# Latent stage of a four-layer kernel: dense products moved within the lead, the conditional's arms swapped, table and square placed in the arm; one output product of the first stage placed behind its conditional

## The chip, the cores and the metric

One Trainium2 chip, eight of its cores. The batch of 32 is split over them, four sequences a core, and every core runs the same program on its own data. The metric is device time in microseconds (us) of the slowest core. Each core has TensorE (PE; PEld is its weight load), VectorE (DVE), ScalarE (ACT), GpSimd (POOL) and SyncE (SP), each with an instruction queue of its own; they meet only at semaphores and at the barriers between stages. ps_... names are PSUM tensors.

## What is computed

Four layers over x (32 x 56 x 256) and a context (32 x 1500 x 256), cut to what matters here:

```python
x = L0(x, ctx)      # cross attention, 32 query heads over 8 KV heads, mask, output product, residual, layernorm
x = L1(x, ctx)      # RWKV block: layernorm, token shift, five mixes, a recurrence over time, feed-forward part
x = L2(ctx, x)      # below; x are the 56 latents of a sequence
x = L3(x, ctx)      # an RWKV block like L1

def L2(ctx, latents):
    h = concatenate([ctx, latents], axis=1)                    # 1500 + 56 keys
    q = (latents @ q_w + q_b)                                  # 16 heads of 16
    kmat, v = split(h @ kv_w + kv_b)
    attn = einsum('bkhd,bnhd->bhkn', q, kmat) / 16
    attn = where(full_mask, attn, -inf)                        # mask_BxS2 for the context, ones for the latents
    out = (softmax(attn) @ v) @ out_w + out_b + latents
    out = rmsnorm(out, postnorm_w)
    return gelu(out @ w1 + b1) @ w2 + b2 + latents
```

## The kernel before

Everything is float32 in these stages. The stages follow one another, each a block of its own whose five instruction streams end in a drain and a barrier: the first attention (its barrier is L988), the first RWKV block (tensors b_...; L1180), the latent attention (L2515; c_..., l_..., f_...), the MLP (L2589; m_...), the second RWKV block (d_...).

*First stage.* TensorE reads a flag and runs its steps in one of two arms, `If(plain)` and `Else` (L849 to L854), which differ in whether a mask is added; `pe_stage(...)` issues a step. The data of this case takes the first of the two in the queue, so TensorE jumps over the other at its end. The last of the FRONT_UNITS inside the steps is the output product of the last pair of sequences (L809), after which VectorE adds the result to x_nat (L965). ScalarE and TensorE also make keys for the latent stage (L228, L235) here and early in the next block. `room` waits for the bank that a unit uses to be read.

*Which arm.* The mask of L2 lets attention see only positions that it marks, and in the data of this case these lie in the last quarter of the context (375 of 1500). The latent stage has two versions. From the mask, in the first RWKV block, VectorE makes a flag that says whether only the last quarter of the context positions is active (`masks`, `choice`; L1714 to L1738). In `latent_attention` (L2483 to L2565) each of the five engines reads it by a value load and branches with `with eng.If(only_last)` (L2506): `last_quarter` stands first, `every_quarter` in the `Else`. The data of this case takes `last_quarter`.

*The common lead of the latent stage.* VectorE adds out_b to x_nat and writes y_nat. TensorE transposes x_nat; ScalarE copies it to x_t; TensorE makes the query products (L2536). Meanwhile SyncE issues the loads of the weights of the last block (`to_load`, L164) and GpSimd clears semaphores. Then comes the branch.

*`last_quarter`* (L2235 to L2480). TensorE: the latents' key products (L2439, banks LAT_K), then, once ScalarE has evacuated these into kt (L2457), the latents' value products (L2448, bank LAT_V), then `all_bodies`: bodies b = -1 to 4 of NV = 4 steps s. In a step TensorE issues

- `rows`: scores for the next batch, two per step, each two products of 32 rows by 112 columns of weights and 431 columns (L2289). Eight (two chunks, four banks) make a batch;
- `turn`: transposes of the current batch's probabilities (L2305; the 56-row tile of odd batches is done by products with the identity, L2303);
- the pieces of the batch before: `weigh` (L2321) multiplies transposed probabilities with v, the wide products of L2350 spread the reciprocals of the sums, and in step 2 of every second batch the output product (L2340) is made.

VectorE takes each score bank in one pass that masks it and finds the row maximum (L2401), copies half of the transposes (L2410), and does the reciprocals (L2394), o_two (L2419) and the addition into y_nat (L2425). Before the loop it makes the queries (L2465, four operations) and adds the value bias for the latents (L2468). ScalarE does the exponential (L2383), the other transposes' copies (L2374) and o_raw (L2367). A `turn` waits for the exponential of its rows.

*The MLP* (L2568 to L2670). ScalarE brings the Sqrt table (`bring_table`, L142), squares y_nat in two pieces with row sums (L2641), takes the root (L2645), brings the Gelu table, and evacuates the transposed and normed y (L2651). TensorE issues three `keep_clock` products of 512 columns into an unused bank (`keep_clock`, L145 to L149: products whose result nobody reads), waits for `normed`, transposes (L2618), and makes the products of both layers (L2627, L2609).

## Time and profile before

| | us |
| --- | --- |
| median of 3 runs | 447.09 (446.9 to 447.75) |
| the profiled execution | 446.7 |
| its span, slowest core (core 0) | 444.9 |
| spans of the eight cores | 439.7 to 444.9 |
| TensorE busy, core 0 | 402.1 (90%) |
| VectorE busy | 244.4 (55%) |
| ScalarE busy | 199.2 (45%) |
| GpSimd busy | 69.8 (16%) |
| mean granted TensorE clock, die 0 / die 1 | 0.899 / 0.904 |

The span runs from the first to the last instruction of a core; the profiled execution's own time holds 1.8 us more, which lie around the span. The shares are means over stages with different limits. In core 0 the latent stage's block lies between about 272 and 357 us, the MLP between 357 and 379. The granted clock is that of TensorE, as a share of full speed: 1.00 is 2.4 GHz and 0.50 is 1.2 GHz.

### The profile page before, as it was taken

The page shows a single profiled execution, that of the slowest core. Times are in us where ns is not written, and L with a number is a line of the kernel's source. Part 1 is how long each engine was busy: PE and PEld are TensorE (multiplying, and loading weights), DVE is VectorE, ACT ScalarE, POOL GpSimd, SP SyncE. Part 2 cuts the span into 40 slices and gives each one's busy share as a digit, 9 for nine tenths or more (in the row PEclk, how much of TensorE's full clock was granted, in tenths as well). Part 3 has the DMA queues.
Part 4 walks back from the last instruction along what each step waited for, and adds up shares of the span by engine and source line. Part 5 has one row for each costly group of instructions (what it writes and reads, how often), then busy time and mean ns, then how long its engine had stood idle before and what let it go on. Part 6 is the DMA issues. An engine that isn't in the chain of part 4 may idle for free. (4 is left out here: it accounts for less than half of the span.)

```text
span 444.9 us, 7406 instructions; the slowest of 8 cores (439.7 to 444.9 us)
## 1 busy us (share of the span) xinstructions
PE 402.1 (90%) x2717; PEld 241.8 (54%) x2717; DVE 244.4 (55%) x547; ACT 199.2 (45%) x343; POOL 69.8 (16%) x100
## 2 busy tenths in 40 slices
PE   8869899999999999987999897799999789799783
PEld 4313344344434544334689776456666555699651
DVE  3556766777779788315649553534334200569441
ACT  2722455865686566883431132634433153340120
POOL 7232301500130000001006211100000010107201
PEclk9978689999999999998999999855558989999887
DMA  7977788076036000004982002700000000000000
GB/s 180 321 190 137 203 217 262 0 163 180 1 78 131 1 2 0 1 1 134 302 295 66 0 0 63 237 1 0 1 1 0 5 4 0 0 3 2 0 0 22
DMA packets 17974, 35.68 MB, mean 80 GB/s; under 512 B 5268, under 2 KB 10532, under 8 KB 17671
## 3 DMA queue, kind: packets, MB, share of 16 engines
q1 hardware_dynamic: 17930, 35.11, 28.8%
q8 instruction: 26, 0.43, 0.4%
q14 instruction: 18, 0.15, 0.1%
HBM read 29.52 MB, written 5.57 MB: 79 GB/s over the span
## 5 line engine op out<-in xcount | busy, mean ns | idle before, releaser
L910 DVE TENSOR_REDUCE part_max<-ps_a 128x1 f32<-128x500 f32 x168 | 104.2, 671 | 33.6 <-PE ps_a L762 32.1
L868 ACT ACTIVATE probs<-ps_a 128x896 f32<-128x896 f32 x96 | 82.6, 912 | 32.4 <-PE ps_a L718 32.3
L762 PE MATMUL ps_a<-ks,q 96*128 96x500 bf16 (+1 forms) x192 | 58.3, 405 | 6.1 <-issue 2.6
L718 PE MATMUL ps_a<-q,ks 99*128 99x448 bf16 x192 | 46.1, 359 | 3.0 <-ACT probs L868 2.8
L738 PE MATMUL ps_a<-probs,vp 128*32 128x224 f32 (+1 forms) x768 | 46.3, 359 | 0.2 <-ACT probs L868 0.2
L762 PEld LDWEIGHTS ps_a<-ks,q 96*128 96x128 bf16 (+1 forms) x192 | 16.1, 101 | 37.7 <-DVE part_max L910 15.0
L738 PEld LDWEIGHTS ps_a<-probs,vp 128*32 128x32 f32 (+1 forms) x768 | 20.0, 109 | 23.4 <-issue 16.2
L718 PEld LDWEIGHTS ps_a<-q,ks 99*128 99x128 bf16 x192 | 17.2, 100 | 27.0 <-issue 8.7
L2401 DVE CUSTOM_DVE_ANT_0 f_masked<-ps_c,l_mp 112x431 f32<-112x431 f32 x32 | 17.9, 604 | 24.6 <-PE ps_c L2289 24.6
L2305 PEld LDWEIGHTS ps_c<-ident,f_probs 112*125 112x125 f32 (+1 forms) x112 | 20.3, 264 | 15.0 <-issue 12.5
L376 PE MATMUL ps_a<-ctx_t,wkv 128*128 128x500 f32 x48 | 25.9, 666 | 0.0
L2305 PE MATMUL ps_c<-ident,f_probs 112*125 112x112 f32 (+1 forms) x112 | 24.3, 382 | 1.4 <-ACT f_probs L2383 1.4
L2289 PE MATMUL ps_c<-l_kt,f_q_two 32*112 32x431 f32 x64 | 23.4, 830 | 0.8 <-DVE f_neg_max L2401 0.8
L2374 ACT ACTIVATE f_probs_t<-ps_c 125x448 f32<-125x448 f32 (+1 forms) x16 | 8.6, 539 | 33.4 <-PE ps_c L2305 28.8
L2383 ACT ACTIVATE f_probs<-f_masked,f_neg_max 112x431 f32<-112x431 f32 x32 | 20.5, 643 | 3.8 <-DVE f_neg_max L2401 3.8
L382 ACT ACTIVATE kv_t<-ps_a,bkv 128x500 f32<-128x500 f32 x12 | 8.1, 675 | 24.6 <-PE ps_a L376 24.6
L398 POOL TENSOR_TENSOR k_rest<-kv_t,k_piece 64x500 f32<-64x500 f32 (+1 forms) x6 | 10.6, 1759 | 47.6 <-ACT k_piece L388 47.6
L2410 DVE COPY f_probs_t<-ps_c 125x448 f32<-125x448 f32 (+1 forms) x16 | 10.0, 623 | 14.1 <-PE ps_c L2305 10.7
L142 ACT ACT_TABLE_LOAD x11 | 14.1, 1283 | 6.7 <-PEq L2515 5.8
L980 POOL TENSOR_TENSOR o_n<-o_raw,den_inv 128x224 f32<-128x224 f32 (+1 forms) x5 | 2.8, 566 | 87.5 <-DVE den_inv L956 67.5
L1821 POOL TENSOR_TENSOR b_rs<-b_rt,b_state 128x224 f32<-128x224 f32 x16 | 10.5, 658 | 27.2 <-DVE b_state L1648 26.5
L376 PEld LDWEIGHTS ps_a<-ctx_t,wkv 128*128 128x128 f32 x48 | 9.5, 214 | 9.0 <-issue 7.7
(319 smaller groups left out, 636.8 us busy)
## 6 DMA issues: line engine op xcount, KB each, us to landing
ctx_t<-in_ctx_t SPq DMA_DIRECT2D x3, 1500.0 KB, 12.3
ks<-k_scr SPq DMA_DIRECT2D x14, 281.2 KB, 5.0
k_scr<-k_piece SPq DMA_DIRECT2D x4, 562.5 KB, 4.7
kept_mlp_w<-in_mlp_w SPq DMA_DIRECT2D x2, 1024.0 KB, 9.6
ctx_t<-in_ctx_t SPq DMA_DIRECT2D x3, 500.0 KB, 7.1
l_kt<-in_mask SPq DMA_DIRECT2D x2, 750.0 KB, 10.3
k_scr<-k_piece SPq DMA_DIRECT2D x4, 375.0 KB, 6.0
l_context<-in_ctx_t SPq DMA_DIRECT2D x4, 375.0 KB, 8.1
```

The lines of the kernel that those rows point to most:

```text
L142: act.activation(warm[:, 1:2], warm[:, 0:1], func).then_inc(done, 1)
L376: mm = pe.matmul(ps[:, bank, 0:SC], wkv[:, k], ctx_t[n % 2][:, k, chunk(c)], start=(k == 0), stop=(k == KC - 1))
L398: eng.tensor_tensor(k_rest[:, at], kv_t[n % 2][0:KD, at], k_piece[:, 0, at], ALU.subtract).then_inc(rest_done, 1)
L718: mm = pe.matmul(out, ks[par][:, 2 * p + j, at], q[b][:, p, j * PW:(j + 1) * PW], start=True, stop=not with_mask)
L738: mm = pe.matmul(ps[32 * c:32 * c + 32, ACC, 0:QW], lhs, probs[unit % PROBS][0:rows, j, h], start=(t == 0 and half == 0), stop=(t == NT - ...
L762: mm = pe.matmul(out, q[n][0:SROWS, half, first:last], ks[n % 2][0:SROWS, 2 * half + j, chunk(c)], start=True, stop=not with_mask)
L868: act.activation(probs[unit % PROBS][0:n].rearrange("p h j n -> p h (j n)"), ps[0:n, bank:bank + 2, 0:PW], ACT.Exp).then_inc(probs_done, 1)
L910: dve.tensor_reduce(part_max[:, i, c:c + 1], ps[:, bank, 0:SC], AX_X, ALU.max).then_inc(row_read, 1)
L2289: pe.matmul(ps[0:2 * L, ROW[u % 4], 0:TF], q_two[own, k, n].rearrange("p h l -> p (h l)"), kt[own, n, k], start=True, stop=True).then_inc( ...
L2305: mm = pe.transpose(to, probs[par][:, 4 * k + i, at], ident[0:2 * L, 0:2 * L])
L2383: act.activation(probs[1 - par][:, u], masked[:, u % 4], ACT.Exp, scale=-1.0, bias=neg_max[1 - par][:, u:u + 1], accum_out=row_sum[1 - par ...
L2401: dve.tensor_tensor_reduce(out=masked[:, u % 4], in0=ps[0:2 * L, ROW[u % 4], 0:TF], in1=keys.mp[b + 1][:], scale=1.0, scalar=-NEG_BIG, op0 ...
```

## The change

1. *The flag.* One value instead of two: `flag` is the maximum of the early positions' activity ("more"), and one small VectorE operation with its wait goes; the copy to integers is of one element. The three mask buffers move to an allocation that lives longer.
2. *The arms.* `every_quarter` stands in the `If`, `last_quarter` in the `Else`. So the engines jump at the entry and fall through at the end, where before they fell in and jumped at the end.
3. *The latents' keys.* L2439's products move ahead of the branch, into the common lead.
4. *The latents' values.* L2448's products are split by pair of sequences (`latent_values`) and stand in body -1 behind the rows of steps 0 and 1. Behind the rows of steps 2 and 3 stand two `keep_clock` products of 224 columns each. VectorE's value sum moves behind its eighth pass of body -1, and TensorE's first wide products wait for it.
5. *The output bias.* y_nat = x_nat + out_b moves on VectorE from ahead of the branch to behind the queries (`base`).
6. *Table and square.* The Sqrt table and the square of the first piece of y_nat move to the end of ScalarE's arm (`first_square`); the MLP keeps the square of the second piece, the root and the rest. The buffers y_square and sum_sq are allocated outside of both.
7. *The MLP's keep-clock products:* one of 512 and one of 256 columns instead of three of 512.
8. *First stage.* The output product of the last pair leaves the steps and stands behind the conditional, for both arms (`output`).

```diff
@@ -801,14 +801,8 @@
...
                             keys.keys(pe, ps[:, 0, 0:SQ], 0, 0)
-                    elif kind == "out":
-                        pe.wait_ge(norm_done, 2 * (n + 1))
-                        for g in range(G):
-                            if n == PAIRS - 1 and g == G // 2:
-                                pe.wait_ge(norm_done, 2 * (n + 1) + 1)
-                            mm = pe.matmul(ps[:, bank, 0:E], o_n[:, n, g].rearrange("p r l -> p (r l)"), wo[:, g],
-                                           start=(g == 0), stop=(g == G - 1))
-                        mm.then_inc(out_mm, 1)
+                    elif kind == "out" and n < PAIRS - 1:
+                        output(pe, n, bank)
@@ -843,6 +837,16 @@
...
+        def output(pe, n, bank):
+            pe.wait_ge(norm_done, 2 * (n + 1))
+            for g in range(G):
+                if n == PAIRS - 1 and g == G // 2:
+                    pe.wait_ge(norm_done, 2 * (n + 1) + 1)
+                mm = pe.matmul(ps[:, bank, 0:E], o_n[:, n, g].rearrange("p r l -> p (r l)"), wo[:, g],
+                               start=(g == 0), stop=(g == G - 1))
+            mm.then_inc(out_mm, 1)
@@ -852,6 +856,8 @@
...
                     pe_stage(pe, s, True)
+            room(pe, len(FRONT_UNITS) - 1)
+            output(pe, PAIRS - 1, front_bank(len(FRONT_UNITS) - 1))
@@ -1727,12 +1733,9 @@
...
                     dve.wait_ge(keys.masks, 5)
-                    dve.tensor_reduce(keys.path[:, 0:1], keys.early_active[:], AX_X, ALU.max).then_inc(keys.masks, 1)
+                    dve.tensor_reduce(keys.path[:], keys.early_active[:], AX_X, ALU.max).then_inc(keys.masks, 1)
                     dve.wait_ge(keys.masks, 6)
-                    dve.tensor_scalar(keys.path[:, 1:2], keys.path[:, 0:1], -1.0, 1.0, ALU.mult, ALU.add)\
-                       .then_inc(keys.masks, 1)
-                    dve.wait_ge(keys.masks, 7)
-                    dve.tensor_copy(keys.flags[:], keys.path[:]).then_inc(keys.masks, 1)
+                    dve.tensor_copy(keys.flag[:], keys.path[:]).then_inc(keys.masks, 1)
@@ -2207,8 +2210,11 @@
...
             all_bodies(act, act_body)
+            act.wait_ge(y_done, 3)
+            first_square(act)
         def on_vector(dve):
+            base(dve)
@@ -2288,6 +2293,16 @@
...
                           kt[own, n, k], start=True, stop=True).then_inc(row_mm, 1)
+            def latent_values(g):
+                for k in range(KC):
+                    for r in range(2):
+                        t0 = (2 * g + r) * L
+                        mm = pe.matmul(ps[HALF * r:HALF * r + HALF, LAT_V, g * E:(g + 1) * E], x_t[:, k, t0:t0 + HALF],
+                                       keys.kv_w[:, k, E:2 * E], start=(k == 0), stop=(k == KC - 1),
+                                       skip_group_check=True)
+                mm.then_inc(lat_v_mm, 1)
@@ -2328,6 +2343,10 @@
...
                     rows(b + 1, 2 * s + 1)
+                if b == -1 and s < PAIRS:
+                    latent_values(s)
+                elif b == -1:
+                    keep_clock(pe, ps[:, ACC, 0:T], ident[:], x_t[:, 0, 0:T], 2)
@@ -2344,6 +2363,8 @@
...
                         pe.wait_ge(o_done, b - 1)
+                    else:
+                        pe.wait_ge(lat_v_read, 1)
@@ -2402,6 +2423,11 @@
...
                             accum_out=neg_max[1 - par][:, u:u + 1]).then_inc(row_read, 1)
+                if b == -1 and s == NV - 1:
+                    dve.wait_ge(lat_v_mm, PAIRS)
+                    dve.tensor_tensor(v_lat[:], ps[:, LAT_V, :].rearrange("p (g e) -> p g e", g=PAIRS),
+                                      keys.v_b[:].unsqueeze(1).to_broadcast([P, PAIRS, E]), ALU.add)\
+                       .then_inc(lat_v_read, 1)
@@ -2433,22 +2459,8 @@
...
         def on_tensor(pe):
-            pe.wait_ge(copied, KC)
-            for m in range(KC):
-                for k in range(KC):
-                    mm = pe.matmul(ps[:, LAT_K[m], 0:T], keys.kv_w[:, k, m * P:(m + 1) * P], x_t[:, k, 0:T],
-                                   start=(k == 0), stop=(k == KC - 1))
-                mm.then_inc(lat_k_mm, 1)
...
             pe.wait_ge(lat_k_read, KC)
-            for g in range(PAIRS):
-                for k in range(KC):
-                    for r in range(2):
-                        t0 = (2 * g + r) * L
-                        mm = pe.matmul(ps[HALF * r:HALF * r + HALF, LAT_V, g * E:(g + 1) * E], x_t[:, k, t0:t0 + HALF],
-                                       keys.kv_w[:, k, E:2 * E], start=(k == 0), stop=(k == KC - 1),
-                                       skip_group_check=True)
-            mm.then_inc(lat_v_mm, 1)
@@ -2457,16 +2469,16 @@
...
             all_bodies(act, act_body)
+            act.wait_ge(y_done, 1)
+            first_square(act)
...
             for m in range(KC):
-                dve.wait_ge(q_made_mm, m + 1)
+                dve.wait_ge(made, m + 1)
...
                                       q_b[:, m:m + 1], q_sel[:, h:h + 1], ALU.add, ALU.mult).then_inc(q_two_made, 1)
-            dve.wait_ge(lat_v_mm, 1)
-            dve.tensor_tensor(v_lat[:], ps[:, LAT_V, :].rearrange("p (g e) -> p g e", g=PAIRS),
-                              keys.v_b[:].unsqueeze(1).to_broadcast([P, PAIRS, E]), ALU.add).then_inc(lat_v_read, 1)
+            base(dve)
@@ -2494,36 +2509,49 @@
...
         ps = ctx.enter_context(nc.psum_tensor("ps_c", [P, 8, 512], F32))
-        x_padded, turned, copied, made, y_based = [sem("0_" + n) for n in "x_padded turned copied made y_based".split()]
+        x_padded, turned, copied, made, lat_k_mm, y_based, table, squared = [
+            sem("0_" + n) for n in "x_padded turned copied made lat_k_mm y_based table squared".split()]
+        def base(dve):
+            dve.wait_ge(inputs.loaded, inputs.count)
+            dve.tensor_tensor(y_nat[:], x_nat[:], out_b[:].unsqueeze(1).to_broadcast([P, PAIRS, E]),
+                              ALU.add).then_inc(y_based, 1)
+        def first_square(act):
+            bring_table(act, warm, ACT.Sqrt, table)
+            square(act, 0).then_inc(squared, 1)
         common = len(sems)
-        last = last_quarter(nc, y_nat, a, (ident, q_b, x_t, q_sel, out_w2, made, copied, y_based, ps), keys, sems, held)
-        every = every_quarter(nc, y_nat, a, (ident, q_b, x_t, out_w, head_scale, odd_mask, made, ps), keys,
-                              sems[common:], sems, held)
-        def either(eng, only_last, which):
-            with eng.If(only_last):
+        last = last_quarter(nc, y_nat, a, (ident, q_w, q_b, x_t, q_sel, out_w2, made, lat_k_mm, base, first_square, ps),
+                            keys, sems, held)
+        every = every_quarter(nc, y_nat, a, (ident, q_b, x_t, out_w, head_scale, odd_mask, made, base, first_square, ps),
+                              keys, sems[common:], sems, held)
+        def choice(eng):
+            return eng.value_load(keys.flag[0:1, 0:1], min_val=0, max_val=1)
+        def either(eng, more, which):
+            with eng.If(more):
+                every[which](eng)
+            with eng.Else():
                 last[which](eng)
-            with eng.Else():
-                every[which](eng)
-        def choice(eng):
-            return eng.value_load(keys.flags[0:1, 1:2], min_val=0, max_val=1)
@@ -2536,36 +2564,37 @@
...
                     mm.then_inc(made, 1)
-                either(pe, only_last, 1)
+                for m in range(KC):
+                    for k in range(KC):
+                        mm = pe.matmul(ps[:, LAT_K[m], 0:T], keys.kv_w[:, k, m * P:(m + 1) * P], x_t[:, k, 0:T],
+                                       start=(k == 0), stop=(k == KC - 1))
+                    mm.then_inc(lat_k_mm, 1)
+                either(pe, more, 1)
...
             def _(dve):
-                only_last = choice(dve)
-                dve.wait_ge(inputs.loaded, inputs.count)
-                dve.tensor_tensor(y_nat[:], x_nat[:], out_b[:].unsqueeze(1).to_broadcast([P, PAIRS, E]),
-                                  ALU.add).then_inc(y_based, 1)
-                either(dve, only_last, 3)
+                either(dve, choice(dve), 3)
...
-def mlp(nc, x_nat, y_nat, ident, warm, inputs, held, old):
+def mlp(nc, x_nat, y_nat, ident, warm, square, sum_sq, inputs, held, old):
@@ -2611,7 +2638,8 @@
...
-                keep_clock(pe, ps[:, 7, 0:FF // 2], ident[:], w1[:, 0, 0:FF // 2], 3)
+                keep_clock(pe, ps[:, 7, 0:FF // 2], ident[:], w1[:, 0, 0:FF // 2], 1)
+                keep_clock(pe, ps[:, 7, 0:FF // 4], ident[:], w1[:, 0, 0:FF // 4], 1)
@@ -2634,14 +2662,10 @@
...
             def _(act):
-                bring_table(act, warm, ACT.Sqrt, table)
-                for g in range(PAIRS):
-                    if g >= 2:
-                        act.wait_ge(squared, g - 1)
-                    act.activation(square[:, g % 2], y_nat[:, g], ACT.Square,
-                                   accum_out=sum_sq[:, g:g + 1]).then_inc(squared, 1)
+                for g in range(1, PAIRS):
+                    square(act, g).then_inc(squared, 1)
                 act.wait_ge(preset, 2)
-                act.wait_ge(squared, PAIRS)
+                act.wait_ge(squared, PAIRS - 1)
```

## Rows read from the trace of the kernel before

**Rows 1.** Stretches, core 0: us; busy PE, PEld, DVE, ACT, POOL; clock; DMA; GB/s.
```profile
276.00:280.00 4.00, 3.37 (x23) 2.88 (x23) 1.77 (x4) 0.90 (x2) 2.83 (x2) 1.00 0.97 277
284.00:288.00 4.00, 2.98 (x14) 1.39 (x12) 3.47 (x14) 4.00 (x14) 0.00 (x0) 0.85 0.66 229
288.00:320.00 32.00, 32.00 (x187) 19.59 (x188) 12.81 (x38) 12.84 (x36) 0.80 (x2) 0.50 0.00 1
```

**Rows 2.** Timeline of core 0's lead: start, us, engine, line, operation, [idle <-releaser].
```profile
276.18 1.77 DVE L2465 TENSOR_SCALAR f_q_two<-ps_c,kept_c_q_b,kept_q_sel 128x224 f32<-128x224 f32 x4 [1.39 <-PE ps_c L2536]
...
276.74 1.68 PE L2439 MATMUL ps_c<-c_x_t,kept_c_kv_w 128*128 128x224 f32 x8
...
279.04 1.95 PE L2448 MATMUL ps_c<-kept_c_kv_w,c_x_t 128*64 128x256 f32 x16 [0.63 <-ACT l_kt L2457]
...
280.92 0.99 PE L2289 MATMUL ps_c<-l_kt,f_q_two 32*112 32x431 f32 x8
...
282.05 0.61 DVE L2401 CUSTOM_DVE_ANT_0 f_masked<-ps_c,l_mp 112x431 f32<-112x431 f32 x1 [0.33 <-PE ps_c L2289]
...
282.59 0.60 DVE L2401 CUSTOM_DVE_ANT_0 f_masked<-ps_c,l_mp 112x431 f32<-112x431 f32 x1
282.70 0.66 ACT L2383 ACTIVATE f_probs<-f_masked,f_neg_max 112x431 f32<-112x431 f32 x1 [3.81 <-DVE f_neg_max L2401]
...
282.72 3.61 PE L2289 MATMUL ps_c<-l_kt,f_q_two 32*112 32x431 f32 x12 [0.81 <-DVE f_neg_max L2401]
...
287.96 1.18 PE L2305 MATMUL ps_c<-ident,f_probs 112*125 112x112 f32 x4 [1.02 <-ACT f_probs L2383]
```

**Rows 3.** The same view, TensorE of core 6, steps of the loop.
```profile
323.74 0.98 PE L2289 MATMUL ps_c<-l_kt,f_q_two 32*112 32x431 f32 x4
...
326.67 0.98 PE L2289 MATMUL ps_c<-l_kt,f_q_two 32*112 32x431 f32 x4
327.58 1.12 PE L2305 MATMUL ps_c<-ident,f_probs 112*125 112x112 f32 x8
...
329.15 0.98 PE L2289 MATMUL ps_c<-l_kt,f_q_two 32*112 32x431 f32 x4
...
333.37 0.98 PE L2289 MATMUL ps_c<-l_kt,f_q_two 32*112 32x431 f32 x4
```

**Rows 4.** The same view, core 0, the stage's end, MLP, next stage's start.
```profile
353.95 0.42 DVE L2425 TENSOR_TENSOR y_nat<-ps_c,y_nat 120x256 f32<-120x256 f32 x1 [2.08 <-PE ps_c L2340]
...
357.26 1.28 ACT L142 ACT_TABLE_LOAD   x1 [5.82 <-PEq L2515]
...
359.65 0.29 ACT L2645 ACTIVATE m_rms<-m_sum_sq,m_eps 128x2 f32<-128x2 f32 x1
...
362.09 0.79 ACT L2651 ACTIVATE m_yt<-ps_m,kept_postnorm 128x224 f32<-128x224 f32 x2 [0.63 <-PE ps_m L2618]
...
379.18 0.75 DVE L1521 BATCH_NORM_STATS2 d_stats<-x_nat 128x6 f32<-128x256 f32 x2 [0.32 <-PEq L2589]
```

**Rows 5.** Branches of L2506: queue, count, min/median/max ns, first and last start.
```profile
L2506 DVEq COMPARE_BRANCH  x2: 56/56/57, 274.1 to 354.0; - x2
...
L2506 PEldq COMPARE_BRANCH  x2: 83/1788/3492, 275.2 to 351.9; - x2
```

**Rows 6.** The same view, VectorE's drain in the latent stage's barrier line.
```profile
L2515 DVEq DRAIN  x1: 59/59/59, 357.0 to 357.0; - x1
```

**Rows 7.** The same view, TensorE's branches in the first stage.
```profile
L849 PEldq COMPARE_BRANCH  x2: 88/1774/3459, 24.4 to 200.7; - x2
```

**Rows 8.** Timeline, TensorE of core 0, score products ten steps apart.
```profile
289.07 1.78 PE L2289 MATMUL ps_c<-l_kt,f_q_two 32*112 32x431 f32 x4
...
339.50 0.98 PE L2289 MATMUL ps_c<-l_kt,f_q_two 32*112 32x431 f32 x4
```

**Rows 9.** Timeline, core 0, end of the first stage, start of the next.
```profile
200.11 1.97 PE L809 MATMUL ps_a<-wo,o_n 128*128 128x256 f32 x8 [0.28 <-POOL o_n L980]
...
204.59 0.75 DVE L1521 BATCH_NORM_STATS2 b_stats<-x_nat 128x6 f32<-128x256 f32 x2 [2.05 <-PEq L988]
```

More of the change, by code:

```diff
@@ L198, in hold_contexts @@
                          for n in range(FIRST_BATCHES, B)]
+        self.mask_p, self.mask_b, self.mask_a = [
+            until.enter_context(nc.sbuf_tensor("l_" + n, [B * NQ, SQ], F32)) for n in ("mask_p", "mask_b", "mask_a")]
     def after_layer0(self, nc, ctx):
@@ L302, in layer0 @@
         FRONT, ACC = (4, 5, 6), 7
+        assert FRONT_UNITS[-1][3:5] == ("out", PAIRS - 1)
         Q_BANKS = (0, 1, 2, 3)
@@ L2228, in last_quarter @@
 def last_quarter(nc, y_nat, a, shared, keys, sems, hold):
-    ident, q_b, x_t, q_sel, out_w2, q_made_mm, copied, y_based, ps = shared
+    ident, q_w, q_b, x_t, q_sel, out_w2, made, lat_k_mm, base, first_square, ps = shared
     kt, v = keys.kt, keys.v
@@ L2480, in last_quarter, with latent_attention @@
         return on_sync, on_tensor, on_scalar, on_vector, on_gpsimd
-def latent_attention(nc, x_nat, y_nat, ident, inputs, keys, to_load, a, held, old):
+LAT_K, LAT_V = (4, 5), 6
+def latent_attention(nc, x_nat, y_nat, ident, warm, square, inputs, keys, to_load, a, held, old):
     sems = []
@@ L2517, in _ @@
             def _(sp):
-                only_last = choice(sp)
-                for more in to_load:
-                    more.load(sp)
+                more = choice(sp)
+                for inputs_ahead in to_load:
+                    inputs_ahead.load(sp)
                 clear(sp, old[1::2])
-                either(sp, only_last, 0)
+                either(sp, more, 0)
             @block.tensor
             def _(pe):
-                only_last = choice(pe)
+                more = choice(pe)
                 for k in range(KC):
@@ L2538, in _ @@
                     mm.then_inc(made, 1)
-                either(pe, only_last, 1)
+                for m in range(KC):
[4 more added lines that the diff above has]
+                either(pe, more, 1)
             @block.scalar
             def _(act):
-                only_last = choice(act)
+                more = choice(act)
                 for k in range(KC):
@@ L2548, in _ @@
                                    ACT.Copy).then_inc(copied, 1)
-                either(act, only_last, 2)
+                either(act, more, 2)
             @block.vector
             def _(dve):
-                only_last = choice(dve)
-                dve.wait_ge(inputs.loaded, inputs.count)
-                dve.tensor_tensor(y_nat[:], x_nat[:], out_b[:].unsqueeze(1).to_broadcast([P, PAIRS, E]),
-                                  ALU.add).then_inc(y_based, 1)
-                either(dve, only_last, 3)
+                either(dve, choice(dve), 3)
             @block.gpsimd
             def _(pool):
-                only_last = choice(pool)
+                more = choice(pool)
                 pool.memset(x_t[:, :, T:T + 8], 0.0).then_inc(x_padded, 1)
                 clear(pool, old[0::2])
-                either(pool, only_last, 4)
+                either(pool, more, 4)
     return sems
-def mlp(nc, x_nat, y_nat, ident, warm, inputs, held, old):
+def mlp(nc, x_nat, y_nat, ident, warm, square, sum_sq, inputs, held, old):
     with ExitStack() as ctx:
@@ L2575, in mlp @@
         eps = sb("eps", [P, 1])
-        square = sb("square", [P, 2, E])
-        sum_sq = sb("sum_sq", [P, PAIRS])
         rms = sb("rms", [P, PAIRS])
@@ L2832, in program, with square @@
         rest_d = inputs("rest_d_loaded", ["d" + n for n in RWKV_REST])
-        with nc.sbuf_tensor("y_nat", [P, PAIRS, E], F32) as y_nat:
-            used_c = latent_attention(nc, x_nat, y_nat, ident, for_latent, keys, (first_d, rest_d), a, h_c, used_b)
+        with nc.sbuf_tensor("y_nat", [P, PAIRS, E], F32) as y_nat, \
+                nc.sbuf_tensor("y_square", [P, PAIRS, E], F32) as y_square, \
+                nc.sbuf_tensor("sum_sq", [P, PAIRS], F32) as sum_sq:
+            def square(act, g):
+                return act.activation(y_square[:, g], y_nat[:, g], ACT.Square, accum_out=sum_sq[:, g:g + 1])
+            used_c = latent_attention(nc, x_nat, y_nat, ident, warm, square, for_latent, keys, (first_d, rest_d), a,
+                                      h_c, used_b)
             h_b.close()
-            used_m = mlp(nc, x_nat, y_nat, ident, warm, for_mlp, h_m, used_c)
+            used_m = mlp(nc, x_nat, y_nat, ident, warm, square, sum_sq, for_mlp, h_m, used_c)
             h_c.close()
```

14 lines of the change are left out of this document (5 added, 9 removed).

## Prediction

> **What bounds the kernel now.** I read the TensorE clock by stretch, then the timeline through the latent stage, then the views of the branch and barrier lines. Core 0 is the slowest core, and its profiled execution took 446.7 us (span 444.9), 0.4 under the median of 447.1. The reader is to see three things.
>
> First, the latent stage's loop runs for some 51 us at half clock. TensorE is at full clock (1.00, its 2.4 GHz) in the lead, at a mean of 0.85 from 284 to 288, and then at 0.50 (1.2 GHz) for the whole stretch 288 to 320, in which it has no idle time at all [rows 1]: a step is as long as its products take at half clock. What it did before the fall: the last dense products of the lead (L2448) ended at 280.99; then came only narrow ones of 32 rows (L2289), twelve records in 3.61 us, at the pace of VectorE's passes over them, and then four transposes [rows 2]. Core 6 runs the same loop with narrow products of 0.98 us, not 1.78, from 323.74 on, and keeps this through steps in which nothing but L2289, transposes and L2321 is issued [rows 3]: the steady loop does not lower the clock; the lead does.
>
> Second, after the last VectorE operation of the stage (353.95 to 354.37) nothing runs until 357.26, where the ordinary stage change, at 379.18, costs 0.32 [rows 4]. The other 2.57 are the jump out of the If arm: VectorE's branch stands at 354.0 and its drain at 357.0 [rows 5, 6], and TensorE's branch took 3492 ns. The same branches at the stage's entry, behind which the arm that runs comes first, took 56 and 83 ns [rows 5]. TensorE's jump out of the first stage took 3459 ns [rows 7].
>
> Third, the MLP opens on ScalarE: table, two squares, root, next table [rows 4].
>
> **The change, part by part.**
>
> *The clock in the loop.* L2448 (1.95 us [rows 2]) moves from ahead of the narrow products to between their first pairs, and four keep-clock products of 224 columns join the last two pairs. So dense products stand until the loop's first step. A row bears on each side: with narrow products alone the clock fell [rows 1, 2]; in core 6 the steady loop, with nothing dense added, kept it [rows 3]. I take it that the clock holds. Its worth: from L2289 at 289.07 to L2289 at 339.50 are ten steps, 50.43 us, at half clock [rows 8]. At full clock, from core 6: a plain step is 329.15 - 326.67 = 2.48, one with the wide products of L2350 326.67 - 323.74 = 2.93, the one with the output product 333.37 - 329.15 = 4.22 [rows 3]. The step whose turn is L2303 (16 products for 8) isn't there; I count it like a wide one. Six plain, three wide, one output: 14.88 + 8.79 + 4.22 = 27.89. Gain 22.5. ScalarE and VectorE keep up with this, since core 6 shows TensorE without idle time in it. Bounds: 0 if the clock falls as before, 22.5 if it never does.
>
> *The lead.* Entering the Else arm is now the taken jump, on every engine. VectorE branches at 274.1, is ready near 277.1 (3.0 [rows 5, 6]) and makes the queries in 1.77 [rows 2]: 278.9. TensorE's branch at 275.2 lets it go at 278.7, and until 278.42 it works off queued products (L2439, now ahead of the branch [rows 2]). The code fetch shares the DMA engines with the weights that SyncE loads, busy 0.97 from 276 to 280 [rows 1], so I take 279.2 for the first narrow product, where it was 280.92. The output bias add (some 0.7 for 512 columns, where a pass over 431 took 0.61 [rows 2]) follows the queries on VectorE and ends before the first score does: nothing. TensorE then has four pairs of at most 0.91 (a step's begin to its transposes, 327.58 - 326.67 [rows 3]), L2448's 1.95 and, ahead of the last pair, two keep-clock products (0.84, half of L2439's 1.68): the last pair is there at 279.2 + 3.64 + 1.95 + 0.84 = 285.6. VectorE's eighth pass began at 282.05 + 7 x 0.54 = 285.8 [rows 2]: the dense products eat the head start. But ScalarE no longer trails. An exponential starts 0.65 behind its pass and takes 0.66 (282.70), so the eighth ends near 285.8 + 1.4 = 287.2, and the turn that waited for it until 287.96 [rows 2] goes then: 0.8 gained, bounds 0 and 1.7 (the whole head start). Its four transposes then take 0.56 (half of 1.12 [rows 3]), not 1.1 (to 289.07): 0.5 more. The value sum (as long) now stands behind the eighth pass on VectorE, ahead of the first passes for the next batch; TensorE waits for these only two pairs later: nothing. The jumps of GpSimd and SyncE delay a bias add that is needed in the third batch, and nothing.
>
> *The exit.* The last arm falls through: 2.57 gone. ScalarE's root table (1.28 [rows 4]) and first square now follow its last copy, and end before the output product and VectorE's add do: hidden; uncovered they would cost 1.9. Bounds of the gain: 2.0 and 2.6.
>
> *The MLP.* From its start to the root was 359.65 - 357.26 = 2.39; without the table, and with one square of the two (at most (2.39 - 1.28) / 2 = 0.56 each), 0.6 is left: 1.8 gained. From the root to the evacuation at 362.09 was 2.44 [rows 4], of which root, table and warm-up take ScalarE some 1.9; the rest was TensorE with keep-clock products and transposes, now fewer: 0.5. Together 2.3, bounds 1.8 and 2.5.
>
> *The first stage.* The last output product (1.97 us from 200.11 [rows 9]) moves behind the jump. The branch then goes out once the key products are queued, about 198.1, so the output starts at 198.1 + 3.46 + 0.15 = 201.7, 1.6 later, and VectorE's add ends near 204.1; with 0.32 the next stage starts at 204.45, not at 204.59 [rows 9]: 0.1. TensorE's idle time there is split in two, so it may keep its clock for the next stage's keys: together I take 0.5, bounds -1 (a longer fetch) and +1.
>
> *The mask chain* loses a small VectorE operation and a wait beside other work, and buffers move: nothing.
>
> Sum: 0.5 + 1.3 + 22.5 + 2.6 + 2.3 = 29.2; 446.7 - 29.2 = 417.5, on the median's basis 418.
>
> The Trainium skill (Runtime: NRT & Kernel Launch, Instruction fetch mechanics) says that a taken branch out of the pages already fetched stalls until a DMA has brought its target. By that rule, and the trace agrees (3492 ns against 83 [rows 5]), a jump isn't removed but moved; were none of it covered at the entry, the exit's 2.6 would be given back.
>
> **The rivals.** (1) *The clock falls in the lead all the same*, in the slowest cores. For it: the jump leaves TensorE idle from 278.4, longer if the fetch waits on the weights. Then only 0.1 + 0.4 of the first stage, 0.8, 2.6 and 2.3 count, 6.2: 440.9. Against: 0.8 us of idle time with dense products on both sides, where the fall came after six without a dense one (280.99 to 287). The Trainium skill (TensorE: Matmul & The Clock Gate, HAM oscillation) puts the loss of the clock on idle gaps of TensorE; here it fell in a stretch with 2.98 of 4 us busy [rows 1]. By that rule alone narrow products would do no harm, the added ones no good, and this case would be the time.
> (2) *It holds in the lead and falls later on some cores.* The step with L2303 and narrow products was never seen at full clock. From there to the output product some 7.5 us would be lost, up to 14 from the first batch: 422 to 432.
> (3) *Slower:* the entry's fetch queues behind the weight loads. If that holds the first narrow product beyond 286, by more than the 4.9 that exit and MLP give, the kernel loses; for a fetch behind a whole load of some 7 us, with the clock falling sooner too, 448.5. Against: the weights have hardly begun at VectorE's branch.
> (4) *It doesn't do what it says:* the arms are laid out so that the exit still jumps, and the clock falls: 446 to 447.
>
> **How the numbers follow.** Chances: the forecast 0.64, (1) 0.12, (2) 0.19, (3) 0.03, (4) 0.02. The forecast's own range is 414 to 422: bounds of lead, exit and first stage (some 2 either way), and a fall of the clock in the last stage that may come elsewhere (2). The range takes in (2): 414 to 432. Faster by over 0.2% (about what a measurement of this kernel can tell from no change) 0.96, within 0.01, slower 0.03.
>
> **What would show it.** Right: clock 1.00 from 276 on, plain steps of 2.5 us, VectorE idle 0.3 at the MLP's start, an entry branch of 3.5 us on TensorE, its first narrow product near 279, the first stage's output product near 201.7. Wrong: 0.50 anywhere after 280, a first narrow product after 280.5, idle time of TensorE in the steps.

## The result, and the profile after

The changed kernel took 449.43 and 450.6 us in its two undisturbed executions; against the kernel before the ratio is 1.0061, with a 95% interval of 1.0032 to 1.0089: 0.6% slower, where 418 was forecast. In other executions of either kernel some cores, mostly a neighbouring pair, are granted a clock of 0.81 for some 160 us (so the median of all four executions was 462.75, with 477.94 the highest), and below "undisturbed" is said of an execution or a core without this.

The first view of the changed kernel is that of the cores: span and mean granted clock.

```profile
core 0: 448.8 us, clock 0.899
core 1: 415.7 us, clock 0.966
...
core 3: 419.5 us, clock 0.956
...
core 5: 418.5 us, clock 0.966
...
core 7: 446.0 us, clock 0.895
```

Six of eight cores have the forecast gain: spans of 414.4 to 419.5, where they had 439.7 to 444.9. Two have nothing of it, and the time is that of the slowest. The stretches of [rows 1] say the same, first of core 0, then of core 3:

```profile
276.00:280.00 4.00, 1.90 (x11) 1.55 (x9) 2.27 (x5) 0.90 (x2) 2.84 (x2) 1.00 0.92 295
284.00:288.00 4.00, 4.00 (x16) 1.22 (x12) 1.24 (x6) 1.91 (x7) 0.00 (x0) 0.50 0.65 228
288.00:320.00 32.00, 32.00 (x153) 17.89 (x152) 12.31 (x37) 12.66 (x36) 0.80 (x2) 0.50 0.00 1
```
```profile
288.00:320.00 32.00, 32.00 (x327) 20.60 (x328) 21.53 (x67) 23.14 (x65) 1.20 (x3) 1.00 0.10 36
```

Where core 3 and core 0 part is in the lead's timeline. The lines that answer to [rows 2], core 0 and then core 3 (L2569 are the latents' key products, L2294 the rows, L2302 the value products, L149 the keep-clock products, L2320 the transposes):

```profile
276.22 1.68 PE L2569 MATMUL ps_c<-c_x_t,kept_c_kv_w 128*128 128x224 f32 x8
281.86 0.98 PE L2294 MATMUL ps_c<-l_kt,f_q_two 32*112 32x431 f32 x4 [3.96 <-issue]
282.76 1.93 PE L2302 MATMUL ps_c<-kept_c_kv_w,c_x_t 128*64 128x256 f32 x8
284.63 1.78 PE L2294 MATMUL ps_c<-l_kt,f_q_two 32*112 32x431 f32 x4
...
298.91 1.78 PE L2294 MATMUL ps_c<-l_kt,f_q_two 32*112 32x431 f32 x4
```
```profile
279.68 1.68 PE L2569 MATMUL ps_c<-c_x_t,kept_c_kv_w 128*128 128x224 f32 x8
282.22 0.98 PE L2294 MATMUL ps_c<-l_kt,f_q_two 32*112 32x431 f32 x4 [0.87 <-DVE f_q_two L2479]
283.13 1.08 PE L2302 MATMUL ps_c<-kept_c_kv_w,c_x_t 128*64 128x256 f32 x8
...
288.85 1.02 PE L149 MATMUL ps_c<-c_x_t,ident 128*128 128x224 f32 x4
289.80 0.98 PE L2294 MATMUL ps_c<-l_kt,f_q_two 32*112 32x431 f32 x4
290.71 1.12 PE L2320 MATMUL ps_c<-ident,f_probs 112*125 112x112 f32 x8
291.76 0.98 PE L2294 MATMUL ps_c<-l_kt,f_q_two 32*112 32x431 f32 x4
```

In core 0 TensorE is idle for 3.96 us ahead of the first row product, in core 3 for 0.87. The next products of core 0 are at half clock, the dense ones too. The idle time is TensorE's jump into the Else arm. Its branch, in cores 0, 1, 5 and 7 (min/median/max ns, start):

```profile
L2538 PEldq COMPARE_BRANCH  x1: 6980/6980/6980, 274.7 to 274.7; - x1
L2538 PEldq COMPARE_BRANCH  x1: 4323/4323/4323, 273.3 to 273.3; - x1
L2538 PEldq COMPARE_BRANCH  x1: 5517/5517/5517, 275.8 to 275.8; - x1
L2538 PEldq COMPARE_BRANCH  x1: 5343/5343/5343, 279.1 to 279.1; - x1
```

In the other four it took 3.7 to 3.9 us. Exit and MLP, core 3, the lines for [rows 4]:

```profile
334.13 0.42 DVE L2451 TENSOR_TENSOR y_nat<-ps_c,y_nat 120x256 f32<-120x256 f32 x1 [2.08 <-PE ps_c L2359]
334.89 1.53 PE L149 MATMUL ps_m<-kept_mlp_w,ident 128*128 128x512 f32 x4 [0.79 <-PEq L2543]
335.47 0.30 ACT L2669 ACTIVATE m_rms<-sum_sq,m_eps 128x2 f32<-128x2 f32 x1
...
354.35 0.75 DVE L1527 BATCH_NORM_STATS2 d_stats<-x_nat 128x6 f32<-128x256 f32 x2 [0.32 <-PEq L2616]
```

From the end of the addition (334.55) to TensorE's restart are 0.34 us, and from there to the next stage 19.5 (354.35 - 334.89), where [rows 4] had 2.9 and 21.9. Core 0 has the same two figures.

What core 0 lost: from TensorE's restart in the latent stage (273.4, was 273.9) to the rows of the loop's second step 25.5 us (298.91 - 273.4), where before had 15.15 (289.07 - 273.92): 10.4 more, of which 1.5 are the later start of the rows and the rest is the lead at half clock, value and keep-clock products included. From there the loop took 65.2 to the last addition's end, as before (65.3), some 49 of it at half clock in both. Exit and MLP gave 5.0 back, and smaller parts ahead of the stage and behind the MLP 1.5: +3.9, and the spans are 448.8 and 444.9.

### The profile page after: what moved, and what is told of

Read it like the earlier page. It is cut to its first block and busy times, and to the rows that moved or that the text cites. A ratio compares the mean times of both kernels' runs of the same rounds, so it can differ in the third digit from the quotient of the medians.

```text
span 448.8 us, 7416 instructions; the slowest of 8 cores (414.4 to 448.8 us)
## 1 busy us (share of the span) xinstructions
PE 405.2 (90%) x2723; PEld 241.8 (54%) x2723; DVE 244.4 (54%) x546; ACT 199.8 (45%) x343; POOL 69.8 (16%) x100
## 5 line engine op out<-in xcount | busy, mean ns | idle before, releaser
L2294 PE MATMUL ps_c<-l_kt,f_q_two 32*112 32x431 f32 x64 | 26.9, 935 | 4.0 <-issue 4.0
L2320 PEld LDWEIGHTS ps_c<-ident,f_probs 112*125 112x125 f32 (+1 forms) x112 | 20.6, 269 | 14.4 <-issue 13.8
L2404 ACT ACTIVATE f_probs<-f_masked,f_neg_max 112x431 f32<-112x431 f32 x32 | 20.5, 645 | 11.8 <-DVE f_neg_max L2422 11.8
L2320 PE MATMUL ps_c<-ident,f_probs 112*125 112x112 f32 (+1 forms) x112 | 24.5, 386 | 0.4 <-ACT f_probs L2404 0.4
```

What stands on the lines that cost most here:

```text
L2294: pe.matmul(ps[0:2 * L, ROW[u % 4], 0:TF], q_two[own, k, n].rearrange("p h l -> p (h l)"), kt[own, n, k], start=True, stop=True).then_inc( ...
L2320: mm = pe.transpose(to, probs[par][:, 4 * k + i, at], ident[0:2 * L, 0:2 * L])
L2404: act.activation(probs[1 - par][:, u], masked[:, u % 4], ACT.Exp, scale=-1.0, bias=neg_max[1 - par][:, u:u + 1], accum_out=row_sum[1 - par ...
```

## The experiments

Theory A: TensorE's entry jump fetches its code behind the weight loads that SyncE issues at the same time (L164); where that takes long, TensorE stands idle with no dense product at hand, and the clock falls for the lead and the loop. Rivals: B, the fetch is long for another reason; C, the narrow products or chance decide, not the idle time.

**e1_hold.** The loads wait until the first row product is done.

```diff
-                for inputs_ahead in to_load:
-                    inputs_ahead.load(sp)
                 clear(sp, old[1::2])
-                either(sp, more, 0)
+                with sp.If(more):
+                    ...                      # loads, then every[0](sp)
+                with sp.Else():
+                    last[0](sp)              # now sp.wait_ge(row_mm, 1)
+                    for inputs_ahead in to_load:
+                        inputs_ahead.load(sp)
```

> The changed kernel with one thing different: SyncE issues the loads of the last block's weights (twelve transfers, L164) only once the first narrow product of the latent loop is done, not while the other engines jump at the entry. Theory A (TensorE's entry jump fetches its code behind these loads; where the fetch takes 5 us or more TensorE idles for over 2 us with no dense product and loses its clock, and then runs the loop at half clock): the entry branch takes 3.2 to 3.9 us in every core, where it took 3.7 to 7.0, no core falls between 275 and 350, spans 414 to 420, time 417 to 421. Rival B (the fetch's length is due to something else, such as the eight cores reading code at once): branches of 5 to 7 us and cores of 445 remain, time about 450. Rival C (it is the narrow products and not the idle time that costs the clock in some cores): the branches are short but one or two cores still fall, time 445 to 450.

Measured: 420.85 to 421.42 us in the three undisturbed executions of seven, ratio to the kernel before 0.9416 (0.9398 to 0.9434). The cores, and the branch of core 3:

```profile
core 0: 415.8 us, clock 0.964
...
core 3: 419.6 us, clock 0.961
...
core 7: 415.7 us, clock 0.963
```
```profile
L2538 PEldq COMPARE_BRANCH  x1: 3717/3717/3717, 278.6 to 278.6; - x1
```

All eight branches took 3.46 to 3.82 us, TensorE's idle time was 0.6 to 0.8, and no core fell between 275 and 350; in all seven executions no undisturbed core has a span above 419.6. B is refuted: the jump and the eight cores are the same, only the loads are gone. Nor is it the chip: e2, below, ran on e1's chip with the loads as they were and had long branches in all cores, and e11, which holds the loads too, ran on e9's chip and had branches of 3.2 to 3.9 us. This version beats both kernels.

That code is fetched at the jump is borne out by the DMA view. In core 0 of e1, whose branch lies at 274.7 to 278.3, these seven packets on queues of the kind "instruction" (packets, MB, share) are the only ones from 274 to 279:

```profile
q14 instruction: 6, 0.05, 3.3%
q8 instruction: 1, 0.02, 1.7%
```

**e2_cover.** Sixteen keep-clock products ahead of TensorE's branch, loads as they are.

```diff
+                keep_clock(pe, ps[:, 7, 0:T], ident[:], x_t[:, 0, 0:T], 16)
                 either(pe, more, 1)
```

> The changed kernel with sixteen keep-clock products of 224 columns (16 x 0.21 = 3.4 us at full clock) queued on TensorE ahead of its branch, so that they run while the code is fetched; the loads stay as they are. Theory A: the entry branches still take 3.7 to 7 us, but TensorE is idle for at most 0.6 to 1 us with dense work ahead, so no core falls; where the fetch is short the fill costs up to 2.6 us: spans 416 to 422, time about 421. Rival C (the dense fill does not protect, the narrow products or chance decide): one or two cores at 445 to 450.

Measured: 453.98 us in the profiled execution, which was undisturbed, with all eight cores at 447 to 452; the kernel before took 446.5 to 448.1 on that chip, so this is 1.5% slower. (The ratio of 1.0346, 1.0284 to 1.0408, takes in executions with cores at 0.81.) Core 0:

```profile
279.40 6.22 PE L149 MATMUL ps_c<-c_x_t,ident 128*128 128x224 f32 x32
289.11 1.78 PE L2294 MATMUL ps_c<-l_kt,f_q_two 32*112 32x431 f32 x4 [3.49 <-issue]
```
```profile
L2538 PEldq COMPARE_BRANCH  x1: 6868/6868/6868, 282.1 to 282.1; - x1
```

The expectation was wrong twice. A product is two records and 0.39 us, so the fill took 6.22 us and not 3.4. And it hardly covered more of the fetch: TensorE worked on for 3.5 us after its branch began (282.1 to 285.6), where it had worked on for 3.2 without the fill (274.7 to 277.9). For the branch itself came 7.0 us after TensorE's restart in the stage (282.1 - 275.1), where it had come after 1.3 (274.7 - 273.4). By then SyncE had come to the last of its loads (281.9 in core 0) and the DMA engines were 90% busy (282 to 289), so every core's fetch was long (5.5 to 7.2 us). Here a fill ahead of the branch postponed the branch.

**e3_arms_back.** The changed kernel with the arms as before (the flag is 1 - more, and `either` has last first).

> The changed kernel with the two arms in the order of before (the arm that runs stands first, so the engines fall in and jump at the end); dense products in the lead, table and square ahead, first stage as changed. Theory A: entry branches of TensorE 0.1 us, no fetch in the lead, clock 1.00 through the loop in all cores; the jump at the end is back (3.4 us for TensorE, 2.6 us on the path, less what it saves at the entry, 0.8 to 1): spans 416 to 421, time 419 to 423. Rival C: cores of 440 and more although nothing idles at the entry.

Measured: 424.48 to 425.69 in the undisturbed executions, ratio 0.95 (0.9481 to 0.9519). No core fell in the lead or the loop: the dense lead holds the clock where no jump stands at the entry. It is 4 us behind e1. In core 0:

```profile
334.67 0.42 DVE L2451 TENSOR_TENSOR y_nat<-ps_c,y_nat 120x256 f32<-120x256 f32 x1 [2.08 <-PE ps_c L2359]
338.09 1.82 PE L149 MATMUL ps_m<-kept_mlp_w,ident 128*128 128x512 f32 x4 [3.46 <-PEq L2543]
```
```profile
339.00:343.00 4.00, 3.98 (x14) 2.90 (x13) 0.84 (x3) 2.29 (x4) 0.46 (x1) 0.57 0.00 0
```

The jump at the exit costs its 2.6 us, and the idle 3.46 us also a short fall of the clock in the MLP, 1.0 to 1.3 us in seven of eight cores (20.5 to 20.8 from its start to the next stage, not 19.5).

**e4_hold_values_ahead.** e1 with the value products ahead of all rows and without keep-clock products, the lead of before.

> As e1 (loads held), but with the latents' value products ahead of all narrow products, as in the kernel before, and without the four keep-clock products: the lead is narrow products alone once more, the entry's idle time is short. If the narrow stretch by itself costs the clock (the prediction's reading): all or nearly all cores fall near 287 and stay at 0.50 for 34 to 51 us, spans 438 to 445, time about 440 (rival 1's sum). If only idle time counts: no core falls, time 417 to 421, and the fill was worth nothing.

Measured: 438.98 and 439.68 in the undisturbed executions, all eight cores of the profile at 434.0 to 437.1. Core 1:

```profile
282.12 0.99 PE L2294 MATMUL ps_c<-l_kt,f_q_two 32*112 32x431 f32 x8
283.93 3.60 PE L2294 MATMUL ps_c<-l_kt,f_q_two 32*112 32x431 f32 x12 [0.81 <-DVE f_neg_max L2408]
287.46 0.69 PE L2310 MATMUL ps_c<-ident,f_probs 112*125 112x112 f32 x4
289.19 1.18 PE L2310 MATMUL ps_c<-ident,f_probs 112*125 112x112 f32 x4 [1.04 <-ACT f_probs L2390]
290.30 1.78 PE L2294 MATMUL ps_c<-l_kt,f_q_two 32*112 32x431 f32 x4
```

No idle time here is longer than 1.04 us, and every core fell. So narrow products alone cost the clock: the prediction's reading of the kernel before was right, and rival (1)'s sum for it (440.9) was within 2 us.

**e5_hold_no_fill.** e1 without the four keep-clock products.

> As e1 (loads held), without the four keep-clock products in the lead; the latents' value products stay split behind the first two pairs of rows. The lead is two narrow pairs shorter in fill, at most 1.9 us (2 x 0.95), less what TensorE then waits for VectorE's passes. If dense products are needed right up to the first loop step: all or most cores fall near 285 to 288, spans about 435, as in e4. If the split value products suffice: no core falls, first transposes 7 to 7.7 us after the first row product where e1 had 8.49, spans 413 to 419, time 419.5 to 421.

Measured: no core of 32 (four executions) under 432. All eight cores of its profile were granted 0.81 at most from about 209 us on, so they are set beside cores with the fill at the same clock: core 1 of this kernel and then core 3 of e8, below, which has the fill:

```profile
288.00:298.00 10.00, 8.35 (x42) 3.37 (x41) 6.57 (x21) 5.98 (x18) 0.34 (x1) 0.81 0.70 239
300.00:346.00 46.00, 46.00 (x280) 29.47 (x279) 18.11 (x54) 18.31 (x51) 0.80 (x2) 0.50 0.03 8
```
```profile
300.00:346.00 46.00, 45.85 (x460) 30.84 (x458) 23.85 (x68) 24.16 (x66) 1.60 (x4) 0.81 0.04 13
```

All eight cores without the fill fell to 0.50 between 298 and 304 and stayed there for some 47 us. None of e8's four cores at 0.81 did, nor did the four of e7, below, which has the fill but not e8's further products (some cores of both dip for 3 to 7 us near 350). In two executions a pair of cores had spans of 432 to 435 while the other six lay at 449 to 456; 432 to 435 is what e4's fallen cores had, so without the fill undisturbed cores fell too. The split value products don't suffice; the keep-clock products are needed.

**e6_hold_idle** was to make TensorE idle without loads in flight, by fourteen small copies on ScalarE ahead of its evacuation of the keys.

> As e1 (loads held, so code comes quickly), but ScalarE does fourteen one-column copies (some 0.2 us each, 2.8 us) before it evacuates the latents' keys, so TensorE is idle between its last key product and the first row product for some 3 us more than the 0.6 to 0.8 of e1, without any load in flight. It measures the idle time by itself. Theory A (idle time of TensorE costs the clock, whatever makes it): a gap of 3 to 3.6 us, half or more of the cores fall there, the fallen ones at 445 to 449 in span, with row products at 1.78. If the loads in flight were the cause and not the idle time: no core falls, spans 417 to 423.

It tested nothing (one execution, 444.57 us, all its cores at 0.81): the copies took 1.41 us in all and lay beside the key products, and the idle time was 0.6 to 1.6.

**e10_hold_idle_long** puts them where they count.

```diff
+            act.wait_ge(lat_k_mm, KC)
+            for j in range(5):
+                if j:
+                    act.wait_ge(idled, j)
+                act.activation(idle_out[:], ps[:, LAT_K[1], 0:T], ACT.Identity).then_inc(idled, 1)
             for m in range(KC):
```

> As e6, with the added work where it counts: ScalarE waits for both key products and then does five copies of 224 columns one after the other, some 0.55 us each, before it evacuates the keys. TensorE is then idle for 3.3 to 3.9 us ahead of the first row product, with no load in flight and a short branch (3.3 to 3.8 us). Theory A (idle time costs the clock, whatever makes it): most cores fall there, row products at 1.78 and spans of 444 to 450; if only the loads in flight matter: no core falls, spans of 417 to 423.

Core 5:

```profile
275.42 1.68 PE L2580 MATMUL ps_c<-c_x_t,kept_c_kv_w 128*128 128x224 f32 x8
279.87 0.98 PE L2295 MATMUL ps_c<-l_kt,f_q_two 32*112 32x431 f32 x4 [2.77 <-ACT l_kt L2475]
280.78 1.08 PE L2303 MATMUL ps_c<-kept_c_kv_w,c_x_t 128*64 128x256 f32 x8
281.79 1.68 PE L2295 MATMUL ps_c<-l_kt,f_q_two 32*112 32x431 f32 x4
```

The idle time is 2.77 us, under the 3.3 expected, the branches 3.4 to 3.8 us, no load in flight; all eight cores of the profile fell, spans 439.4 to 445.4, time 447.2 and 447.39 in the two undisturbed executions. In the other two, one core each came out at 417 and so kept its clock. So idle time of 2.8 us cost the clock in 30 of 32 cores, though no load was in flight. C is refuted, since not one of e1's 48 undisturbed cores fell with the same products, and with e1 this closes A's chain: loads, long fetch, idle time, clock. The Trainium skill (TensorE: Matmul & The Clock Gate, HAM oscillation) puts the loss of the clock on idle gaps; e10, with 2.77 us of idle time, agrees in the cause. By that rule alone e4 would have kept its clock, and there the measurement decides: both ways exist.

**e7_hold_first_back.** e1 with the first stage as before.

> As e1, with the first stage as before (its last output product inside the arm, ahead of the jump). The prediction gave the move 0.5 us (bounds -1 and +1): then this kernel is at 421.7. The other reading: in the trace of before, six cores have a short fall of the clock at 204 to 208 and none at 252 to 259, and 69.3 us from the next block's start to the latent stage; in the changed kernel and e1 most cores have none at 204 but one at 252 to 259 and take 71.9. If the move shifts the fall to a dearer place, this kernel has 69.3 in most cores and is faster than e1 by 1 to 2.5 us: 418.7 to 420.2.

One undisturbed execution, 420.36, against 420.85 to 421.42 on another chip. Of four undisturbed cores two need 69.3 us from the next block's start to the latent stage and two 72.3. The short fall at 204 is there in all, the one at 252 in two. In the first profiles the one at 204 is there in all eight cores of the kernel before and in one of the changed kernel's, the one at 252 in two and in four. So the move takes one fall away and seems to make another likelier; within 1 us it can't be told which is worth more, and the half microsecond of the prediction stays open.

**e8_hold_bridge** and **e11_hold_bridge_again**, the same kernel: e1 with two keep-clock products ahead of a wait in both RWKV blocks.

```diff
                         elif name == "inv":
-                            pe.wait_ge(s["grs"], c + 1)
                             room(unit)
+                            if i == 0:
+                                keep_clock(pe, ps[:, bank[unit], 0:2 * P], ident[:], w1[:, 0], 2)
+                            pe.wait_ge(s["grs"], c + 1)
```

> As e1, with two keep-clock products of 256 columns in both RWKV blocks ahead of the wait for the group's reciprocals (L1361), where TensorE is idle 0.97 us after products of 56 columns and where the clock falls for 3.4 or 6.8 us in most cores (252 to 259 and 396 to 403). If they hold the clock there: 69.0 instead of 71.9 us in the first block, some 1.5 to 3 us less in the last one, spans 412 to 416, time 416 to 418.5. If the fall comes all the same or moves: within 1 us of e1.

> The kernel of e8 once more, for a time with all cores undisturbed. In e8 the undisturbed cores had spans of 411.7 to 415.0. If those are typical: spans 411 to 416, time 416 to 418.5, 3 to 4 us under e1 (421.2).

Every execution had cores at 0.81, so there is no time to set beside e1's, and the 416 to 418.5 us expected was not seen. The undisturbed cores of both profiles have spans of 411.7 to 415.1, those of e1 415.7 to 419.6, those of e7, on e8's chip, 414.2 to 417.9. Core 3 of e1, then core 1 of e8:

```profile
248.00:262.00 14.00, 12.72 (x72) 9.06 (x71) 4.24 (x11) 1.71 (x5) 1.30 (x2) 0.76 0.00 0
392.00:404.00 12.00, 7.95 (x57) 5.02 (x56) 4.60 (x13) 2.73 (x7) 0.00 (x0) 0.86 0.00 0
```
```profile
248.00:262.00 14.00, 13.04 (x88) 9.42 (x87) 6.75 (x20) 3.59 (x9) 1.32 (x2) 1.00 0.00 0
392.00:404.00 12.00, 8.86 (x55) 6.79 (x54) 6.34 (x18) 3.09 (x6) 0.00 (x0) 1.00 0.00 0
```

The two short falls are gone in all eight undisturbed cores of the two profiles, worth 3 to 4 us a core.

**e9_changed_again**, the changed kernel on another chip.

> The changed kernel once more, to see how TensorE's entry branch and the fall spread over cores and executions (first profile: branches 3.7, 3.7, 3.8, 3.9, 4.3, 5.3, 5.5 and 7.0 us; the cores with 5.3 and 7.0 fell). Theory A: in each execution one or more of the eight cores fall in the lead (spans 444 to 450), the others lie at 414 to 424; in the profile the cores that fall are those with a branch above 5 us; time 448 to 452. If the first result was chance: executions with no fallen core, at 420.

No execution came out near 420. The lowest of eight took 453.5 us, set by core 4 (451.7), an undisturbed core; the kernel before took 446.4 to 447.0 there, so this is 1.5% slower, where the first chip had 0.6. (The ratio of 1.0296, 1.0235 to 1.0356, takes in executions with cores at 0.81.) In the profile three of the six undisturbed cores fell; core 4:

```profile
278.12 1.68 PE L2569 MATMUL ps_c<-c_x_t,kept_c_kv_w 128*128 128x224 f32 x8
284.13 1.78 PE L2294 MATMUL ps_c<-l_kt,f_q_two 32*112 32x431 f32 x4 [4.34 <-issue]
```

The branches of the three took 7.4, 6.6 and 4.8 us with 4.34, 3.56 and 1.82 of idle time; the three that held had 3.6 to 3.7 and 0.63 to 0.68. The bound of 5 us that I had set for the branch is not sharp: 4.8 fell here, and 5.5 (idle 2.49) held in core 5 of the first profile.

**e12_before_hold**, the kernel before with its loads held.

> The kernel before with its weight loads held in the same way as in e1 (behind the first row product). It has no jump at the entry. Theory A (the loads matter only by the code fetch of the entry's jump): within 0.2% of the kernel before, clock at 0.50 from 287 to 338 as before, time 446.5 to 448. If the loads slow the lead in another way (ports, ScalarE or VectorE accesses), the lead is shorter and the time 1 us or more less.

Ratio 0.9998 (0.9978 to 1.0018). Where no jump stands at the entry, the loads cost nothing that this interval can show.

## Why the prediction was wrong

*The clock in the loop: the reason right, the forecast for the slowest core wrong.* Narrow products took the clock (e4), value and keep-clock products together keep it (e1, e5). The worth was right: in core 3 from 291.76 to the last addition's end at 334.55 are 42.8 us, where before had 65.3, a gain of 22.5 for 22.5.

*The lead: the step that failed.* The prediction said that TensorE's branch at 275.2 "lets it go at 278.7", with 0.8 us of idle time, taking the fetch from the jumps of [rows 5, 7], 3.5 us each. Those were made with few transfers or none in flight (DMA share 0.03 and 0.00 around them); this one is made after VectorE's and ScalarE's jumps and after SyncE has issued the first of its loads (thirteen by the DMA view, not twelve). The DMA share of 0.97 stood in [rows 1], and I let it cost 0.5 us. In the row that answers, the fetch took 3.7 to 7.0 us. The cores with 3.7 to 3.9 had their first row product 5.2 to 5.4 us after the stage's start, as the sum had it (279.2 - 273.9 = 5.3); core 0 had it after 8.5. Among eight cores the longest fetch counts, and one duration from one core was no estimate of that. The gain of 1.3 in the lead wasn't there even in cores that held: 14.9 us to the rows of the loop's second step in core 3 (291.76 - 276.87), where before had 15.15, 0.3 gained. There the sum had a second, smaller fault. It let the turn that waits for ScalarE's eighth exponential go when that ends, 13.3 us after the stage's start, and left out what TensorE still has queued behind the fourth pair: the second two keep-clock products and the loop's first pair (288.85 and 289.80, 0.9 us each). TensorE came to its transposes after 13.8 (290.71 - 276.87), 0.5 later. And it then had all eight to make, 1.05 us, where the sum counted the last four, 0.56: another 0.5.

*The exit:* 2.6 forecast, 2.6 measured in core 0 and 2.4 to 2.6 in the others. In e3 the jump's idle time cost another microsecond through the clock, which the sum hadn't.

*The MLP:* 2.4 for 2.3, table and first square hidden as said.

*The first stage:* 0.5 forecast; open (e7). TensorE's output product began at 201.65 in core 0, the forecast was 201.7, and the latent stage began 0.5 earlier there (273.41). That the short fall of the clock could move to 252 and cost 2.9 us there (71.9 us from the next block's start to the latent stage in core 3, 69.0 in core 0) stood in none of the bounds, and it is most of why e1 is at 421 and not at 418.

*The rivals.* What happened is (1), given 0.12, and its cause was (3)'s, given 0.03: the fetch behind the weight loads. Both were mispriced. (1) took 0.8 off the lead, but with the dense products in it a lead that starts late and runs at half clock is 10.4 us longer. That is 11.2 on top of 440.9, or 452; 450 was measured. (3) set its point at a first row product beyond 286; it came at 281.9 already, since not the delay but the clock it costs decides. "The weights have hardly begun at VectorE's branch" was true for VectorE and not for TensorE, whose branch comes 1.1 us later. (2) did not happen: every core that kept its clock in the lead kept it through the loop, the step with the narrow identity products included. Nor did (4): the exit took 0.34 us. The Trainium skill (Runtime: NRT & Kernel Launch, Instruction fetch mechanics) says that a taken branch whose target is not among the pages already fetched waits for a DMA of it; the trace agrees (the seven instruction packets of e1), and what that costs was the question: 3.5 us or 7.

## What to carry to other kernels

A taken branch has to fetch its code by DMA; here that took TensorE 3.2 to 3.9 us with no load in flight and 3.6 to 7.4 us behind loads. Place it where no large transfer is in flight, or hold the transfers until every engine has landed, and read its duration on all cores, for the slowest decides. Work queued ahead of a branch can postpone the branch by about as much as it was meant to cover (e2). When a stretch is kept warm by filler, price also the case in which the clock falls all the same, because the filler then runs at half clock.

## What the runs showed that I had not expected

- An idle stretch of 2.77 us, with dense products on both sides, cost the clock in eight of eight cores of a profile, and in 30 of 32 over all four executions (e10); of the idle stretches of 1.8 to 2.5 us in undisturbed cores (changed kernel twice, e2) three cost it and one did not, and of those up to 1.3 in these kernels' leads none. What decides in between is open.
- Once down, the clock stayed down for 51 to 68 us in the undisturbed cores of the changed kernel's profiles, through a loop in which TensorE has no idle time, though the same loop keeps full clock when it enters with it.
- The same jump took 3.7 us in one core and 7.0 in another of the same execution, with the same loads issued in each. That the loads make it long is shown (e1); why it is long in one core and not in its neighbour is open.
